# Keeping half of the weight tiles in SBUF between two passes, and moving the gate product ahead of the FFN product

### Which function is being tuned?

```
xn = layernorm(x)                                  # over the 2048 features
a = tanh(xn @ Wa.T + ba); b = tanh(xn @ Wb.T + bb) # 64 states
h_t = a_t * h_{t-1} + b_t                          # scan over 4096 tokens
scale = mean(|W|)                                  # W is 2048 x 2048
w_t = clip(round(W / (scale + 1e-10)), -1, 1)      # -1, 0 or 1
y = x + xn + hs @ Wout.T + bout + xn @ (w_t * scale).T + bias
```

### What does the change do?

Three things are changed. The magnitude pass is moved ahead of the preparation of Wa, Wb and Wout on all engines; its loads come right after x, and Wout and Wb are loaded behind them, Wout in one transfer instead of 16. The last eight tiles of W go to eight places (RES) where they stay for the second pass, so GpSimd loads only the first eight tiles again, each when a place comes free; the second pass runs in the order 8 to 15, 0 to 7, and keeps its comparison in a float32 view of xnT instead of g_sb. In the loop the gate product stands ahead of the first FFN half instead of between the halves.

```diff
--- before.py
+++ after.py
@@ -110,6 +110,8 @@
         s_st0, s_st1 = sem("s_st0"), sem("s_st1")
         s_wl0, s_wl1 = sem("s_wl0"), sem("s_wl1")
         s_wlb0, s_wlb1 = sem("s_wlb0"), sem("s_wlb1")
+        s_r = [sem(f"s_r{i}") for i in range(8)]
+        s_q = [sem(f"s_q{i}") for i in range(8)]
         s_wl2, s_wl3 = sem("s_wl2"), sem("s_wl3")
         s_wlb2 = sem("s_wlb2")
         s_sgn2 = sem("s_sgn2")
@@ -157,6 +159,9 @@
         block = e(nc.Block())
 
         N_SMALL = 7 * 16
+        RES = [(outb, 0), (outb, D), (sqscr, 0), (g_sb, 0),
+               (vv, 0), (vv, D), (wtile, 0), (wtile, D)]
+        ORDER = list(range(8, NW)) + list(range(8))
 
         @block.sync
         def _(sync):
@@ -167,16 +172,10 @@
             sync.dma_start(out=bbsb[:, :], in_=bb_d[:, :]).then_inc(s_small, 16)
             sync.dma_start(out=bo16[:, :], in_=bo_d[:, :]).then_inc(s_small, 16)
             sync.dma_start(out=bi16[:, :], in_=bi_d[:, :]).then_inc(s_small, 16)
-            for j in range(NW):
-                sync.dma_start(out=wosb[:, 64 * j:64 * (j + 1)],
-                               in_=wo_d[128 * j:128 * (j + 1), :]
-                               ).then_inc(s_wol, 16)
             sync.dma_start(out=sx[:, 0:D], in_=x_d[0:TT, :]).then_inc(s_x0, 16)
             sync.dma_start(out=sx[:, D:2 * D],
                            in_=x_d[TT:2 * TT, :]).then_inc(s_x1, 16)
-            sync.wait_ge(s_cast, 1)
-            sync.dma_start(out=wasb[:, :], in_=wb_d[:, :]).then_inc(s_wbl, 16)
-            for j in range(NW):
+            for j in range(8):
                 if j >= 4:
                     sync.wait_ge(s_wabs, j - 3)
                 sl = j % 4
@@ -185,6 +184,20 @@
                 sync.dma_start(out=buf[:, so:so + D],
                                in_=wf_d[128 * j:128 * (j + 1), :]
                                ).then_inc(s_wl[sl], 16)
+            for j in range(8, NW):
+                buf, so = RES[j - 8]
+                gate = {12: 7, 13: 8, 14: 5, 15: 6}.get(j)
+                if gate is not None:
+                    sync.wait_ge(s_wabs, gate)
+                sync.dma_start(out=buf[:, so:so + D],
+                               in_=wf_d[128 * j:128 * (j + 1), :]
+                               ).then_inc(s_r[j - 8], 16)
+            sync.dma_start(
+                out=wosb[:, :].rearrange("p (j s) -> p j s", j=NW),
+                in_=wo_d[:, :].rearrange("(j p) s -> p j s", p=128)
+            ).then_inc(s_wol, 16)
+            sync.wait_ge(s_cast, 1)
+            sync.dma_start(out=wasb[:, :], in_=wb_d[:, :]).then_inc(s_wbl, 16)
             for k in range(NT - 2):
                 sync.wait_ge(s_xnbs, k + 1)
                 sync.wait_ge(s_v, k + 1)
@@ -195,6 +208,21 @@
 
         @block.scalar
         def _(scalar):
+            for j in range(NW):
+                if j < 8:
+                    sl4 = j % 4
+                    buf = wtile if sl4 < 2 else vv
+                    so = (sl4 % 2) * D
+                    scalar.wait_ge(s_wl[sl4], 16 * (j // 4 + 1))
+                else:
+                    buf, so = RES[j - 8]
+                    scalar.wait_ge(s_r[j - 8], 16)
+                if j >= 2:
+                    scalar.wait_ge(s_pam, j - 1)
+                scalar.drain()
+                scalar.activation(xnT[:, (j % 2) * D:(j % 2 + 1) * D],
+                                  buf[:, so:so + D], AF.Abs
+                                  ).then_inc(s_wabs, 1)
             scalar.wait_ge(s_small, N_SMALL)
             scalar.copy(wabb[:, :], wasb[:, :]).then_inc(s_cast, 1)
             scalar.wait_ge(s_wabtr, 1)
@@ -214,31 +242,21 @@
             ).then_inc(s_wabcp, 1)
             scalar.copy(babr[0:1, 0:64], basb[:, :])
             scalar.copy(babr[0:1, 64:128], bbsb[:, :]).then_inc(s_bab, 1)
-            scalar.wait_ge(s_wol, 16 * NW)
+            scalar.wait_ge(s_wol, 16)
             scalar.drain()
             scalar.copy(wob[:, :], wosb[:, :]).then_inc(s_woc, 1)
             scalar.wait_ge(s_wotr, 1)
             scalar.drain()
             scalar.activation(wocv[0:64, :], ptr[0:64, :], AF.Identity,
                               bias=0.0, scale=-1.0).then_inc(s_wocp, 1)
-            for j in range(NW):
-                sl4 = j % 4
-                buf = wtile if sl4 < 2 else vv
-                so = (sl4 % 2) * D
-                scalar.wait_ge(s_wl[sl4], 16 * (j // 4 + 1))
-                if j >= 2:
-                    scalar.wait_ge(s_pam, j - 1)
-                scalar.drain()
-                scalar.activation(xnT[:, (j % 2) * D:(j % 2 + 1) * D],
-                                  buf[:, so:so + D], AF.Abs
-                                  ).then_inc(s_wabs, 1)
             scalar.wait_ge(s_bc, 5)
             scalar.wait_ge(s_thr, 1)
             scalar.drain()
             scalar.copy(hsbe[64:65, :], spare[0:1, 128:256]).then_inc(s_hrow, 1)
-            for j in range(NW):
+            for pos in range(NW):
+                j = ORDER[pos]
                 for grp in range(2):
-                    scalar.wait_ge(s_wtr, 2 * j + grp + 1)
+                    scalar.wait_ge(s_wtr, 2 * pos + grp + 1)
                     scalar.drain()
                     scalar.copy(
                         w_rhs[:, :].rearrange("p (c o) -> p c o", c=NCH)
@@ -331,22 +349,23 @@
             vector.tensor_copy(negs128[:, :], spare[:, 3:4])
             vector.tensor_copy(invs64[:, :], spare[0:64, 4:5])
             vector.drain().then_inc(s_thr, 1)
-            for j in range(NW):
-                sl = j % 3
-                buf = outb if sl < 2 else sqscr
-                so = (sl % 2) * D if sl < 2 else 0
-                vector.wait_ge(s_wlb[sl], 16 * (j // 3 + 1))
+            gv = xnT[:, :].bitcast(F32)
+            for pos, j in enumerate(ORDER):
+                if j >= 8:
+                    buf, so = RES[j - 8]
+                else:
+                    buf, so = RES[j]
+                    vector.wait_ge(s_q[j], 16)
                 vector.drain()
-                vector.tensor_scalar(g_sb[:, :], buf[:, so:so + D],
+                vector.tensor_scalar(gv[:, :], buf[:, so:so + D],
                                      thr128[:, :], None, OP.is_ge)
-                if j >= 2:
-                    vector.wait_ge(s_wtr, 2 * j - 2)
+                if pos >= 2:
+                    vector.wait_ge(s_wtr, 2 * pos - 2)
                 vector.drain()
-                vector.scalar_tensor_tensor(wbn[:, (j % 2) * D:(j % 2 + 1) * D],
-                                            buf[:, so:so + D],
-                                            nthr128[:, :], g_sb[:, :],
-                                            OP.is_le, OP.subtract
-                                            ).then_inc(s_tern, 1)
+                vector.scalar_tensor_tensor(
+                    wbn[:, (pos % 2) * D:(pos % 2 + 1) * D],
+                    buf[:, so:so + D], nthr128[:, :], gv[:, :],
+                    OP.is_le, OP.subtract).then_inc(s_tern, 1)
 
             def sums_sqs(j):
                 jsl = j % 2
@@ -412,6 +431,17 @@
 
         @block.tensor
         def _(tensor):
+            tensor.wait_ge(s_cvecv, 1)
+            for j in range(NW):
+                tensor.wait_ge(s_wabs, j + 1)
+                for c in range(NCH):
+                    ins = tensor.matmul(
+                        spare[:, 0:1],
+                        xnT[:, (j % 2) * D + 128 * c:(j % 2) * D + 128 * (c + 1)],
+                        onescolb[:, :],
+                        start=(j == 0 and c == 0),
+                        stop=(j == NW - 1 and c == NCH - 1))
+                ins.then_inc(s_pam, 1)
             tensor.wait_ge(s_cast, 1)
             for c in range(NCH):
                 ins = tensor.transpose(ptr[:, 64 * c:64 * (c + 1)],
@@ -433,17 +463,6 @@
                                        wob[:, 64 * j:64 * (j + 1)],
                                        sidn[:, :])
             ins.then_inc(s_wotr, 1)
-            tensor.wait_ge(s_cvecv, 1)
-            for j in range(NW):
-                tensor.wait_ge(s_wabs, j + 1)
-                for c in range(NCH):
-                    ins = tensor.matmul(
-                        spare[:, 0:1],
-                        xnT[:, (j % 2) * D + 128 * c:(j % 2) * D + 128 * (c + 1)],
-                        onescolb[:, :],
-                        start=(j == 0 and c == 0),
-                        stop=(j == NW - 1 and c == NCH - 1))
-                ins.then_inc(s_pam, 1)
             tensor.wait_ge(s_acc, 16)
             tensor.matmul(spare[0:1, 0:1], acc[:, 0:1], onescol[:, :],
                           start=True, stop=True).then_inc(s_psum1, 1)
@@ -458,14 +477,14 @@
                           start=True, stop=True)
             tensor.matmul(spare[0:1, 128:256], invs0[:, :], onesrf[:, :],
                           start=True, stop=True).then_inc(s_bc, 5)
-            for j in range(NW):
-                sl = j % 2
+            for pos in range(NW):
```

(54 more changed lines are left out.)

### What does the profiler show before the change?

How to read it: one execution, slowest core, us unless ns; L and a number is a source line. 1 busy time by engine, 2 the same in 40 slices (tenths; PEclk the granted TensorE clock), 3 DMA queues, 4 the chain that set the end, 5 groups by cost and what they waited for, 6 DMA issues and landing times.

```text
span 767.9 us, 11310 instructions; the slowest of 8 cores (761.0 to 767.9 us)
## 1 busy us (share of the span) xinstructions
PE 588.6 (77%) x3804; PEld 308.7 (40%) x3804; DVE 348.8 (45%) x303; ACT 235.6 (31%) x250; POOL 214.0 (28%) x742
## 2 busy tenths in 40 slices
PE   0021244418999988999999999999999998999995
PEld 0021244414444444444444444444444444444442
DVE  0000199962544455554444444555554445555421
ACT  2176445523222332222222222332222233222220
POOL 1000022532333333333333333333333333333310
PEclk9999999999999999999999999999999999999998
DMA  8969468701223322222333333322232222222221
GB/s 230 305 208 337 154 197 270 246 1 55 111 111 110 111 110 110 111 110 111 113 121 129 132 134 129 123 111 111 110 111 109 111 110 111 111 110 111 110 85 80
DMA packets 17071, 103.02 MB, mean 134 GB/s; under 512 B 4566, under 2 KB 4598, under 8 KB 4598
## 3 DMA queue, kind: packets, MB, share of 16 engines
q1 hardware_dynamic: 9590, 51.96, 20.3%
q0 software_dynamic: 7424, 50.34, 17.2%
HBM read 68.73 MB, written 33.55 MB: 133 GB/s over the span
## 4 chain that ended last, share of the span: by engine, by line
PE 70%; DMA 9%; DVE 8%; DVEq 3%; issue 3%; ACT 2%; SPq 2%; POOLq 1%; ACTq 1%; POOL 0%
PE pffn L499 15%; PE pffn L502 15%; PE pffn L524 14%; PE pffn L528 14%; DVE outb L391 5%; PE pab L514 4%; DMA vv<-wf 4%; DMA wasb<-wb 2%; DVE wbn L345 2%; DMA outb<-wf 2%; PE ptr L538 2%; PE ptr L543 2%; SPq L171 2%; DVEq L344 1%; ACT xnT L232 1%
## 5 line engine op out<-in xcount | busy, mean ns | idle before, releaser
L499 PE MATMUL pffn<-w_rhs,xnT 128*128 128x512 bf16 x512 | 195.1, 381 | 41.6 <-DVE outb L391 41.1
L502 PE MATMUL pffn<-w_rhs,xnT 128*128 128x512 bf16 x512 | 195.1, 381 | 0.0
L524 PE MATMUL pffn<-w_rhs,xnT 128*128 128x512 bf16 x512 | 194.0, 379 | 0.0
L528 PE MATMUL pffn<-w_rhs,xnT 128*128 128x512 bf16 x512 | 194.0, 379 | 0.0
L380 DVE TENSOR_TENSOR_SCAN hs<-sa,h_in,sb 64x128 f32<-64x128 f32 x32 | 15.2, 476 | 220.8 <-ACT sb L266 220.8
L499 PEld LDWEIGHTS pffn<-w_rhs,xnT 128*128 128x128 bf16 x512 | 50.2, 98 | 113.7 <-issue 57.6
L265 ACT ACTIVATE sa<-pab 64x128 f32<-64x128 f32 x32 | 8.7, 271 | 281.5 <-PE pab L514 281.5
L587 POOL TENSOR_SCALAR mm_<-sums 128x1 f32<-128x1 f32 x32 | 9.8, 307 | 275.7 <-DVE sqscr L359 267.0
L391 DVE SCALAR_TENSOR_TENSOR outb<-pffn,negs,vv 128x1024 f32<-128x1024 f32 x32 | 41.1, 1283 | 77.2 <-PE pffn L554 77.2
L357 DVE TENSOR_REDUCE sums<-sx 128x1 f32<-128x2048 f32 x32 | 73.2, 2286 | 3.0 <-issue 0.6
L502 PEld LDWEIGHTS pffn<-w_rhs,xnT 128*128 128x128 bf16 x512 | 50.2, 98 | 57.4 <-issue 1.3
(11 more groups left out here) (101 smaller groups left out, 584.5 us busy)
## 6 DMA issues: line engine op xcount, KB each, us to landing
sx<-x SPq DMA_DIRECT2D x32, 1024.0 KB, 5.2
y<-outb POOLq DMA_DIRECT2D x32, 1024.0 KB, 4.8
outb<-wf POOLq DMA_DIRECT2D x11, 1024.0 KB, 6.8
wtile<-wf SPq DMA_DIRECT2D x8, 1024.0 KB, 10.8
vv<-wf SPq DMA_DIRECT2D x8, 1024.0 KB, 10.8
sqscr<-wf POOLq DMA_DIRECT2D x5, 1024.0 KB, 7.1
wasb<-wa SPq DMA_DIRECT2D x1, 512.0 KB
wosb<-wout SPq DMA_DIRECT2D x16, 32.0 KB, 10.0
```

Of the source, the lines that this page charges most:

```text
L499: tensor.matmul(pffn[:, 0:512], lhs, w_rhs[:, 2048 * c:2048 * c + 512], start=st_, stop=False)
L502: tensor.matmul(pffn[:, 512:1024], lhs, w_rhs[:, 2048 * c + 512:2048 * c + 1024], start=st_, stop=False)
L524: tensor.matmul(pffn[:, 1024:1536], lhs, w_rhs[:, 2048 * c + 1024:2048 * c + 1536], start=st_, stop=False)
L528: ins = tensor.matmul(pffn[:, 1536:2048], lhs, w_rhs[:, 2048 * c + 1536:2048 * c + 2048], start=st_, stop=False)
```

### How fast was the old version?

| What | Value |
|---|---|
| median of 3 runs | 769.01 us (767.87 to 769.36) |
| profiled execution, its own time | 769.48 us |
| its span on the slowest core | 767.9 us (cores: 761.0 to 767.9) |
| granted TensorE clock of that core | 0.996 |
| busy: TensorE, VectorE, ScalarE, GpSimd | 588.6, 348.8, 235.6, 214.0 us |
| DMA rate from 60 to 80 us (magnitude pass) | 340 GB/s, DMA share 1.00 |
| last magnitude sum reaches VectorE | 89.97 us |
| first ternary instruction | 94.65 us |
| first layernorm statistics on VectorE | 156.45 us |
| first token tile normalized on ScalarE | 173.03 us |

### What happened to the run time?

The edit saved 4.7% of the run time.

The changed kernel takes 731.97 us (median of 8 runs, 731.66 to 732.42) against 768.31 us for the kernel before in the same comparison; the ratio is 0.9526, 95% interval 0.9516 to 0.9537. The forecast was 730 us, 719 to 741.

What follows compares the result with a forecast made beforehand. The prediction took the weight set-up, about 173 us, and 32 token tiles of 18.2 us, paced by TensorE, as the bound. 769 - 23 (loop) - 15.5 (set-up) = 730.5 us; it predicted 730 us, 719 to 741.

Steps and rivals of the forecast that it cites:

- The loop: At each token-tile boundary, the gate product fills TensorE's idle time: 1.15 - 0.4 = 0.75 us, times 31: 23 us.
- The set-up: Before the first token tile: earlier ternarizing, fewer small waits and GpSimd's returned wait together save 15.5 us.
- The magnitude pass: In the set-up, 19.4 MB at 340 GB/s take 57 us, so the pass ends near 65 us instead of 90.
- The preparation of Wa, Wb and Wout ahead of the threshold: In the set-up, the threshold waits for it, 7.75 us from Wb's cast; ternarizing starts near 82.6 instead of 94.65: 12 us.
- The 2.67 us before the first statistics: At the set-up's end, GpSimd, without late reloads before its 16 small transfers, gives back this 2.67 us wait.
- The weight tiles kept in SBUF: In the ternary pass, bound by VectorE at 3.81 us a tile, only small waits go, about 1 us.
- The path to a slower kernel: Wout's single transfer delays Wb by tens of microseconds and the gate product waits for both copies: about 775 us; slower 0.02.

### Why was the prediction right in its total, and where its parts were off?

**The main cause.** The kernel got faster mainly because TensorE's gate product (1.15 us a tile) left the seam between the FFN halves and now fills the time in which TensorE waited for VectorE's eviction at the tile boundary. The tile shrank from 18.22 to 17.30 us, 0.92 us over 31 boundaries, 28.5 us in the trace. With the reordered loop alone, on the old set-up, the kernel took 742.36 us against 769.5: 27.1 us. With the gate product in its new place but made to wait for that eviction, the changed kernel rose from 731.97 to 758.09 us, though the gate results were still early. Both show that the filled idle time is the gain, and that neither the earlier scan nor the weight tiles kept in SBUF have a visible part in it.

**The loop was under-sized.** The prediction held that the second half of the gate product would wait for ScalarE's second transposed copy, so that the FFN restarts 0.4 us later than before, and counted 0.75 us a boundary, 23 us. The wait is there, 0.32 us behind that copy, but the FFN restarts only 0.23 us later (1.56 against 1.33 us behind the output product): the copy ends 0.97 us behind the output product, the second half of the gate product starts 0.15 us after it, and the FFN issues 0.44 us after that. I had allowed about 0.2 us more for the hand-over and those eight products, and over 31 boundaries that is the 5.5 us between 23 and 28.5. The mechanism was right and this term too small.

**The set-up was over-sized.** Predicted were 15.5 us; the trace shows 9.5 us between the slowest cores, and the comparison with the reordered loop alone leaves 9.2 to 10.4 us. Of the 6 us that are missing, 3.9 are a later magnitude sum and 2.1 a wait that stayed. Of the 9.5 us, 7.2 are what an average core gained, and 2.3 come from the slowest core's lying closer to the others; the prediction had no term for that, and what drew the cores together was not tested. Three terms:

- The magnitude pass. I had its sum near 65 us; it came at 68.88 us. The middle of the pass ran at 340 GB/s, as taken from the profile before, but the first 20 us carried 222 GB/s. At 340 they would have carried 20 x (340 - 222) = 2,360 KB more, 6.9 us of transfer, where I had left about 5 us for the start: 65 us less 57 of transfer and less the 2.8 us from the last tile's magnitudes (66.11 us) to the sum. The profile before had shown 235 GB/s in its first 20 us, and I used the rate of the middle for the whole. Wout's transfer, queued right behind the last weight tile, moved during the end of the pass; at 340 GB/s its 0.52 MB are at most 1.5 us, an estimate that no run tests.
- The preparation of Wa, Wb and Wout ahead of the threshold. Its mechanism and size were right: 7.73 us from the cast of Wb to the first threshold product (7.75 predicted), 4.2 us more to the first ternary instruction (4.34 in the profile before, from 90.31 us on). The prediction took 4.6 for that last part, counted from the finished sum, which the table of before gives as 94.65 - 89.97 = 4.68; its terms add up to 82.85 and not 82.6 us. So the late sum passed straight through, and ternarizing began at 86.54 instead of 82.6 us. That this order held back the set-up was shown by moving the threshold products ahead of the preparation: 722.93 us, 9.0 us less. Of the 21 us by which the magnitude sum came earlier, 13.4 us were spent on preparation that used to be done while tiles were loading.
- The 2.67 us before the first statistics. I took them for GpSimd being busy with its 16 small transfers. This step of the reasoning was wrong: the row of the chain names a wait of GpSimd's sequencer, not the cause, and in the profile before, GpSimd had issued those transfers by 155.46 us, before VectorE even began the first sums at 156.45 (GpSimd's line there: `146.05 9.41 POOL L576 DMA_DIRECT2D wocv<-cneg  x16`). Only 0.5 us came back. About 2 us more belongs to VectorE: with the sums of the second token tile moved out of GpSimd's way, the step that had run beside their square fell from 2.03 to 0.22 us, and the kernel took 730.24 us against 731.97. The first step kept its 2.02 us with VectorE idle; its cause was not found.

The Trainium skill, "GPSIMD Engine Reference", section "Specifications", says that GpSimd's SBUF interfaces are shared with VectorE and contended by VectorE instructions in a two-port mode or with two SBUF inputs. The trace agrees: the square, which reads two SBUF inputs, runs from 154.25 to 156.53 us, and the GpSimd instruction beside it takes until 156.59.

**The weight tiles kept in SBUF** were given 1 us, and that was right by the trace: the ternary pass went from 61.80 to 60.93 us. No run has them alone, nor the earlier magnitude pass alone. VectorE starts a tile every 3.81 us before and after, so fewer reloads took away only the small waits for data.

**The sum.** 28.5 + 9.5 = 38.0 us in the two profiled executions (767.9 to 729.9 us), 36.3 us between the medians (768.31 to 731.97 us). The forecast of 38.5 us came that close by luck: an under-sized loop (5.5 us) and an over-sized set-up (6 us) cancelled. The path to a slower kernel did not open: the one Wout transfer did not hold up Wb, which landed 4.6 us after its issue, and TensorE's wait for the second copy was 0.32 us a tile.

### What carries over to other kernels?

Where an engine that sets the pace idles at a boundary for another engine's result, look for work of its own that doesn't need that result; what it gains is the work's length less the new hand-over, and the hand-over is read from the rows around the boundary. When a stage is moved ahead, list what each in-order engine now has to do between that stage's end and its consumer: work that was hidden under a load comes onto the path. A wait in the chain should be checked against the timeline of the suspected cause before its return is counted as a gain. And a transfer rate read in the middle of a pass is no rate for its start.

### What did the runs show of the hardware?

- A GpSimd instruction that takes 0.19 us alone was stretched to 2.01 us beside VectorE's square with two SBUF inputs, and became 0.19 us again when the square was moved.
- GpSimd's first small arithmetic instruction of the program came 2.02 us late, also in the kernel where VectorE was idle beside it (from 152.79 us) and GpSimd's last transfer had been issued 24 us before. The cause is open.
- In the kernel with the threshold first, the granted TensorE clock was 0.50 on some cores during the ternary pass (1.2 GHz, core 0 from 100 to 140 us) and 1.00 on others (core 1). Before it fell on core 0, TensorE had been busy 6.22 us of the 10 us from 80 to 90; on core 1, where it did not fall, 7.05 us. VectorE sets the pace there: it was busy 19.15 us of the 20 us from 100 to 120 on both cores. The ternary pass took no longer for it, 65.36 us on either core.
